# Scan stage: the gate's product on GpSimd, from a ScalarE copy of the sums in PSUM

## The edit

`gated` leaves VectorE's loop over the sequences (the last sequence's, after the loop, stays there). In its place ScalarE copies psY into v (`copy_y`), and GpSimd multiplies v by silu(z) in place after its HC of state 1. TensorE's first sum of a sequence waits for the copy in place of the product. `out` goes from state 2 to 3, the add of its result and the statistics after it from 3 to 4, and several parts of the routing of s-1 move by one state.

```diff
                 pe.wait_ge(hc_ready, s * NB + n + 1)
                 if n == 0:
-                    at_least(pe, y_ready, s)
+                    at_least(pe, y_copied, s)
...
-                    if n == 2 and before:
+                    if n == 3 and before:
                         out(s - 1)
...
-                    if n == (10 if after else 8) and before:
+                    if n == (10 if after else 9) and before:
                         logits(s - 1)
...
-                    if n == (11 if after else 9) and before:
+                    if n == (11 if after else 10) and before:
                         R.pe_1b(nc, pe, s - 1, 1 - b)
...
         def _(act):
+            def copy_y(s):
+                act.wait_ge(y_summed, s * NB + NB)
+                nc.scalar.activation(v[:, :, :], psY[:, :, :], ACT.Copy).then_inc(y_copied, 1)
...
+                    if n == 1 and before:
+                        copy_y(s - 1)
                     if n == 1 and older:
                         R.act_back(nc, act, s - 2)
...
-                    if n == (6 if after else 5) and before:
+                    if n == (7 if after else 6) and before:
                         R.norm.act_root(nc, act, s - 1)
...
-                    if n == (9 if after else 7) and before:
-                        R.act_rows(nc, act, s - 1, 1 - b, (s - 1) // 2)
                     if n == 10 and after:
                         size(s + 1, 0)
                     if n == (10 if after else 8) and before:
+                        R.act_rows(nc, act, s - 1, 1 - b, (s - 1) // 2)
+                    if n == (10 if after else 9) and before:
                         R.act_1(nc, act, s - 1, 1 - b)
...
-                    if n == (12 if after else 10) and before:
+                    if n == (12 if after else 11) and before:
                         R.act_2(nc, act, s - 1)
...
                     nc.gpsimd.tensor_tensor(HC[:, n % RP, :, :], H[:, n % RH, :, :], BC[...].to_broadcast([P, DT, SEQ]), ALU.mult).then_inc(hc_ready, 1)
+                    if n == 1 and there(s - 1):
+                        pool.wait_ge(y_copied, s)
+                        pool.wait_ge(z_done, s * DT)
+                        nc.gpsimd.tensor_tensor(v[:, :, :], v[:, :, :], zs[:, (s - 1) % 2, :, :], ALU.mult).then_inc(y_ready, 1)
...
                     state(s, n)
-                    if n == 1 and before:
-                        gated(s - 1, 1 - b)
                     if n == 1 and later:
                         take(s + 2)
                         small.begin(N.dve_stats(nc, chain, s + 2))
-                    if n == 3 and before:
+                    if n == 4 and before:
                         add(s - 1)
                         small.begin(R.norm.dve_stats(nc, chain, s - 1))
...
-                    if n == (7 if after else 5) and before:
+                    if n == (8 if after else 6) and before:
                         small.begin(R.dve_0(nc, dve, chain, s - 1, 1 - b, (s - 1) // 2))
-                    if n == (12 if after else 10) and before:
+                    if n == (12 if after else 11) and before:
                         small.begin(R.dve_2a(nc, dve, chain, s - 1, 1 - b))
...
-                    if n == (13 if after else 11) and before:
+                    if n == (13 if after else 12) and before:
                         small.begin(R.dve_2b(nc, dve, chain, s - 1, 1 - b))
```

More of the change, by code:

```diff
@@ L1360, in scan_stage @@
             sem, "projected low_ready one_ready dt_summed v_half v_ready abs_ready u_ready l_ready rest_ready sized delta_ready ux_ready".split())
-        dA_ready, dBx_half, dBx_done, h_half, h_ready, hc_ready, y_summed, y_ready, out_summed, added, cleared = map(
-            sem, "dA_ready dBx_half dBx_done h_half h_ready hc_ready y_summed y_ready out_summed added cleared".split())
+        dA_ready, dBx_half, dBx_done, h_half, h_ready, hc_ready, y_summed, y_copied, y_ready, out_summed, added, cleared = map(
+            sem, "dA_ready dBx_half dBx_done h_half h_ready hc_ready y_summed y_copied y_ready out_summed added cleared".split())
         block = st.block()
```

## The program it belongs to

```python
xz = einsum('bld,ed->bel', layernorm(x), W_in); x, z = xz[:, :256], xz[:, 256:]
xc = gate[0] * silu(conv1(x)) + gate[1] * silu(conv2(x))
dt_low, B, C = split(xc.T @ W_x.T)              # 64, 16, 16
delta = softplus(dt_low @ W_dt.T + b_dt);  A = -exp(A_log)
h_t = h_{t-1} * exp(delta_t * A) + delta_t * B_t * xc_t     # per channel and state
y_t = sum_n h_t[n] * C_t[n] + D_param * xc_t
out = einsum('bld,od->blo', y * silu(z), W_out)             # then x = x + out
```

## Baseline

| what | value |
|---|---|
| time, median of 3 | 3273.33 us |
| profiled execution's own time | 3275.42 us |
| its span | 3273.6 us |
| PE busy | 2507.1 us (77%) |
| DVE busy | 2070.7 us (63%) |
| ACT busy | 1566.0 us (48%) |
| POOL busy | 1697.5 us (52%) |
| scan stage, first and last sum into psY | 1779.7 and 2885.9 us |

### Profiler output for the unedited kernel

How to read it: one execution, slowest core, us unless ns; L and a number is a source line. 1 busy time by engine, 2 the same in 40 slices (tenths; PEclk the granted TensorE clock), 3 DMA queues, 4 the chain that set the end, 5 groups by cost and what they waited for, 6 DMA issues and landing times. The chain is left out here.

```text
span 3273.6 us, 49074 instructions
## 1 busy us (share of the span) xinstructions
PE 2507.1 (77%) x12952; PEld 1771.4 (54%) x12952; DVE 2070.7 (63%) x6083; ACT 1566.0 (48%) x3093; POOL 1697.5 (52%) x1349
## 2 busy tenths in 40 slices
PE   3319996776399964459988888988888888769991
PEld 3319895654299843349973333343333343339981
DVE  4334445654444444244545999999999999955543
ACT  3105554654255543225545666556665656425550
POOL 4645441244345435645442566666776667645541
PEclk9999998987599976579999999999999999979996
DMA  9127773110277732157753433433443333337776
GB/s 312 45 88 219 218 213 104 42 59 31 64 221 221 216 119 90 44 163 224 218 168 109 141 131 131 130 130 136 144 145 132 131 130 136 124 92 225 220 217 174
DMA packets 268819, 479.26 MB, mean 146 GB/s; under 512 B 37453, under 2 KB 181803, under 8 KB 268560
## 3 DMA queue, kind: packets, MB, share of 16 engines
q1 hardware_dynamic: 225280, 405.41, 40.4%
q0 software_dynamic: 34816, 68.00, 5.8%
q10 hardware_dynamic: 8592, 4.33, 0.4%
HBM read 383.22 MB, written 98.54 MB: 147 GB/s over the span
## 5 line engine op out<-in xcount | busy, mean ns | idle before, releaser
L1736 POOL TENSOR_TENSOR ssm_HC<-ssm_H,ssm_BC 128x1024 f32<-128x1024 f32 x255 | 599.8, 2352 | 410.3 <-DVE ssm_psX L1806 340.5
L1492 PE MATMUL ssm_psY<-ssm_HC,ident 128*128 128x512 f32 x1020 | 514.4, 629 | 115.4 <-POOL ssm_HC L1736 115.4
L1650 ACT ACTIVATE ssm_dA<-ssm_delta,A 128x511 f32<-128x511 f32 x512 | 333.0, 710 | 192.4 <-DVE ssm_H L1815 123.2
L1492 PEld LDWEIGHTS ssm_psY<-ssm_HC,ident 128*128 128x128 f32 x1020 | 189.5, 196 | 379.9 <-POOL ssm_HC L1736 191.5
L1813 DVE TENSOR_TENSOR_SCAN ssm_H<-ssm_dA,ssm_psX 128x512 f32<-128x512 f32 x256 | 309.6, 1209 | 0.0
L1815 DVE TENSOR_TENSOR_SCAN ssm_H<-ssm_dA,ssm_psX 128x512 f32<-128x512 f32 x256 | 305.2, 1192 | 0.0
L471 POOL DMA_INDIRECT xslots<-att_r_xn,att_r_idx x128 | 128.0, 1000 | 231.2 <-DVE att_r_idx L451 193.1
L877 POOL DMA_INDIRECT a_back<-a_yr,a_to_row x144 | 139.8, 971 | 161.3 <-DVE a_yr L952 126.7
L877 POOL DMA_INDIRECT b_back<-b_yr,b_to_row x144 | 139.8, 971 | 161.2 <-DVE b_yr L952 125.5
L877 POOL DMA_INDIRECT d_back<-d_yr,d_to_row x144 | 139.8, 971 | 154.1 <-DVE d_yr L952 118.2
L877 POOL DMA_INDIRECT c_back<-c_yr,c_to_row x144 | 139.8, 971 | 152.3 <-DVE c_yr L952 117.9
(11 more groups left out here) (566 smaller groups left out, 5891.4 us busy)
## 6 DMA issues: line engine op xcount, KB each, us to landing
ssm_BC<-bc_rows SPq DMA_DIRECT2D x128, 1024.0 KB
a_W<-in_l_pack SPq DMA_DIRECT2D x72, 514.0 KB
b_W<-in_l_pack SPq DMA_DIRECT2D x72, 514.0 KB
c_W<-in_l_pack SPq DMA_DIRECT2D x72, 514.0 KB
d_W<-in_l_pack SPq DMA_DIRECT2D x72, 514.0 KB
a_xs<-xslots SPq DMA_DIRECT2D x72, 131.0 KB
b_xs<-xslots SPq DMA_DIRECT2D x72, 131.0 KB
c_xs<-xslots SPq DMA_DIRECT2D x72, 131.0 KB
```

Source lines behind the costliest of these rows:

```text
L1492: last = nc.tensor.matmul(psY[:, dt, :], k.ident[:, :], HC[:, n % RP, dt, :], start=(n == 0), stop=(n == NB - 1))
L1650: last = nc.scalar.activation(dA[:, n % RA, dt, 1:], delta[:, b, dt, 1:], ACT.Exp, scale=A[:, dt, n:n + 1])
L1736: nc.gpsimd.tensor_tensor(HC[:, n % RP, :, :], H[:, n % RH, :, :], BC[:, n // CHUNK % SLOTS, 1, n % CHUNK:n % CHUNK + 1, :].to_broadcast([ ...
```

## Expected

VectorE bounds the scan stage; of 18.3 us taken off it, most becomes waiting for TensorE's gather, leaving 1.4 + 2.4 = about 4 us, less 1 us for overlap and moved rows: 3270 us, 3261 to 3279.

## On the chip

The kernel now needs 0.57% more time.

The changed kernel takes 3291.42 us (median of 10 runs, 3284.53 to 3303.44) against 3273.4 us: ratio 1.0057, 95% interval 1.0043 to 1.0071. It is 18 us slower; the forecast was 3270 us, 3261 to 3279.

What follows compares the result with a forecast made beforehand.

Steps and rivals of the forecast that it cites:

- What bounds the stage: Scan stage: VectorE sets the pace, busy 67.5 to 68.1 us in stretches of 69 us, one sequence each.
- The gain of 18.3 us: Gate's product off VectorE, 1.221 us in each of fifteen sequences: 18.3 us, were nothing else in the way.
- about 4 us: Gain left: about 0.7 us in each of two sequences without a wait, 1.2 us in each of the last two.
- The step that failed: GpSimd's product, about 2.35 us, fits into idle time; its overlap with psX writes may cost a few tenths per sequence.
- the moved parts: Rows moved by a state: 1 us off the gain, taken together with GpSimd's overlap with the psX writes.
- the sum: Loop's gain: 1.4 + 2.4 = about 4 us, with 1 us taken off for the overlap and moved rows.
- The other side: Overlap slows VectorE, or later output projection and row normalization delay delta, 1 us a sequence: 3284 us; slower 0.15.

## Afterwards

### Why the prediction was wrong

**What bounds the stage: right.** VectorE was said to set the pace, at 67.5 to 68.1 of 69 us. With the gate's product all but left out, and the add of the gathered rows put one state later, the kernel fell to 3236.6 us, and VectorE was still busy for 910 of 917 us of the loop.

**The gain of 18.3 us turns into a wait: right.** The prediction said that the add right behind the product waits for TensorE's gather already, and would wait as much longer, leaving about 4 us. In the changed kernel it waits 27.1 us where it waited 12.4: 14.7 us of the 18.3. Taking the product off VectorE, with GpSimd's all but left out, was worth 0.12% (4 us, from two ratios whose intervals overlap) with the add in its place and 0.79% (26 us) with the add one state later.

**The step that failed: what the added product costs VectorE.** The prediction took GpSimd's product as lying off the path, saw its overlap with VectorE's writes of psX (u*B into PSUM, ahead of each scan), and put 1 us for it and the moved parts together. The writes beside the product were not slowed (0.67 to 0.68 us each); each has one input in SBUF. But between these writes stand small operations of the routing, and the first with both inputs in SBUF, a product of 128 x 64 elements (L425), was held until GpSimd's product ended: 1814 ns on average against 217 ns, 23.9 us in all, and 1.8 us more for another such operation in the first sequence. This is the main cause of the slower kernel: 25.7 us where the sum had at most 1. The product that left VectorE (18.3 us, and 3.0 us of its own waits) and the 14.7 us by which the add waits longer bring that to some 19 us; 18 were measured. The kernel before with nothing added but one product on GpSimd that nobody waits for took 3294.24 us against 3276.4 us, 0.50% more; the changed kernel with the product moved to where VectorE mostly waits or works with one SBUF input took 3279.31 us and not 3291.42 us, and the held operation was back at 0.22 us in 13 of 15 sequences.

By the Trainium skill, page "SBUF — State Buffer", section "Who interferes with whom", a VectorE instruction with two SBUF inputs and a GpSimd instruction that reads SBUF exclude each other for a whole instruction, the later one waiting, and a VectorE instruction with at most one such input doesn't contend outside the two-port modes. This case's trace agrees: 217 to 1906 ns (median) for two inputs, 0.08 us from the product's end to that of the held operation, and no change for the psX writes beside the product.

The profile of before had the sign of it. L1759, with both inputs in SBUF, took 1225 ns in its first instance, before GpSimd's first HC (H*C of one state). In each of the 15 later ones it starts beside an HC, takes 1.42 to 1.86 us, and ends 1.08 to 1.10 us after that HC, as in this one (HC ends at 1958.62, L1759 at 1959.72):

```profile
1956.27 2.35 POOL L1736 TENSOR_TENSOR ssm_HC<-ssm_H,ssm_BC 128x1024 f32<-128x1024 f32 x1
1958.03 1.69 DVE L1759 SCALAR_TENSOR_TENSOR ssm_rest<-ssm_rest,ssm_pre 128x1024 f32<-128x1024 f32 x1
```

And GpSimd's HC of a state waited for psX of the next one (282.3 us of idle time), so that it runs under the scans, whose second input lies in PSUM. By the timelines this wait kept GpSimd out of the gaps where the small operations stand; the new product, put straight after HC of state 1, has no such wait and fell into the next gap. The prediction read that wait as idle time to be filled.

**The other side had been named, with too little weight.** An overlap that slows VectorE by 1 us a sequence was given as the strongest way to a slower kernel, 3284 us. The hold was 1.7 us a sequence, and its condition, the number of SBUF inputs, was not seen.

**The moved parts: small.** Alone they took the kernel to 3279.59 us, 1.0016 (1.0000 to 1.0032), not told apart from nothing with certainty. They bear on why the hold-up's removal gave back 13 us and not 24. In the kernels that have them and no hold-up, TensorE's granted clock was lower: 0.93 to 0.94 from 1838 to 2755 us against 0.96 before, and 0.59 over the last sums and the gather of one sequence, which then took 6.2 us, against 1.00 and 3.7 us in one of before. The add waited 35.2 to 37.6 us there with the product off VectorE, against 27.1 us. That the moves bring the clock down isn't shown: the changed kernel has them too, at 0.97.

### What to carry to other kernels

Before work is put on GpSimd beside a busy VectorE, list what VectorE runs in that stretch by the number of its SBUF inputs; one 128 x 64 product of two SBUF tiles, 0.22 us long, was held 1.7 us in 14 of 15 sequences. Look also at where the new work pushes that engine's old work: with the product moved ahead, GpSimd's own HC held the same operation for 1.8 to 1.9 us in each of the last two sequences. A wait of an engine for something that it doesn't read may be there to keep it out of such a stretch. And before time is taken off the limiting engine, look at the next wait on that engine in program order: here one add, moved by one state, decided between 4 and 26 us of gain.

### What the runs showed of the hardware

- A held instruction shows as a long one with no idle time before it (L425: 1.91 us, idle 0.0), so the table of waits doesn't name it; the group's mean against the kernel before does.
- The hold-up is not special to the new product: in the kernel before, L1759 (two SBUF inputs) ended 1.08 to 1.10 us after GpSimd's HC in all 15 sequences in which the two met.
- GpSimd's f32 product of 128 x 1024 elements took 2.35 us with two tiles and 1.90 us with one tile as both inputs and the output.
- TensorE came back from about 4 us of idle time at full clock in some sequences and at a lower mean clock in others: over the last sums and the gather it was granted 1.00 and 0.71 of full speed after 3.84 us of idle time each, and 0.59 after 4.01 us. In the changed kernel the add behind the gather (L590) waited 0.33 us in one sequence and 3.39 us in another.
